# Counting edges in groups of seven tiles instead of four

## The chip, the cores and the metric

The kernel runs on one core of one Trainium2 chip. The metric is the device time of one execution in microseconds; smaller is better. The engines are named as the profile names them: PE (the matrix engine; its weight loads are PEld), DVE (vector), ACT (scalar), POOL (general purpose) and SP (DMA queues). A name with a q behind it, as DVEq, is the sequencer of that engine, which computes addresses, loads registers and takes branches.

## The reference

One layer of a graph network on 1250 nodes with 768 features, beside an attention with random features, and behind both a mixture of eight experts. What matters here is the graph part: an aggregation over 41250 directed edges, sorted by destination.

```
edge_index = jnp.stack([src, dst])                   # 41250 edges, sorted by dst
msg = relu(x[src]) + 1e-7
alpha = segment_softmax(msg * t, dst, 1250)          # per destination and feature
agg = segment_sum(msg * alpha, dst, num_segments=1250)
z = relu(batchnorm((agg + x) @ W1 + b1)) @ W2 + b2
```

## The kernel before

The message of an edge depends on its source alone. So numerator and denominator of the softmax are products of a 1250 x 1250 matrix of edge counts, CT (source by destination), with exp(msg) and msg*exp(msg). The kernel builds CT first (the stage that is changed) and multiplies by it afterwards (`aggregate`, L1712).

**The stage.** The edges lie in 324 tiles of 128. Destinations are cut into NB = 25 blocks of DB = 50; a block's edges are contiguous, since they are sorted. For each tile the kernel makes two one-hot matrices: `ohl` (128 edges x 128, where the source lies within its row of 125) and `ohk` (128 edges x 500, ten rows of sources times 50 destinations). One matmul `ohl^T x ohk` (L1706) adds the tile's counts into a PSUM bank, 128x500. A tile that lies across the edge of two blocks is taken in both; edges outside the block match no column of `ohk`.

**Groups.** Tiles are taken in groups of GT = 4, one group to a turn of a hardware loop, and a block takes as many groups as cover its tiles: the number is computed on the chip (L1029 to L1032) and read into registers. There are GT slots of `ohl` and `ohk`. The work of one group:

- DVE (L1309 to L1314) makes `ohk` in every slot, and before it `ohl` in the odd slots. Each waits until the matmul of this slot in the group before has ended (s_ohf).
- ACT (L850 to L856) makes `ohl` in the even slots by two operations: a distance |low - column| for each of them first (`dist`, L852), then relu(1 - distance) (L856), which waits for the slot. A distance waits only for the `ohl` that used its buffer before.
- PE (L1702 to L1706) takes the tiles in order; it waits for s_oh (DVE) at each, and for s_od (ACT) at the even ones.

**Turn of a block.** Ahead of each block's loop PE, ACT and DVE each load two registers for a later block (L453, L454; none is left to load at the last blocks). PE opens the block's bank with a matmul of zeros (L1700) and closes it with a small one (L1707). ACT copies the counts of the block before into CT after its own loop (L803). Banks 4 to 7 are used in turn.

**Between them.** ACT also makes exponentials ahead of blocks 5 and 12 (L822, L826) and a rounded product ahead of 9 and 17 (L833), DVE a product ahead of 7 and 15 (L1301); POOL prepares messages beside all this (L643, L645, L655, L657). The order is written out by hand in each engine's program. The first `aggregate` waits for all 25 copies.

Of the kernel before, what the change touches and what calls it, by code (L numbers as in the profile page):

```python
# [12 lines left out]
BF16, FP16, I32 = mybir.dt.bfloat16, mybir.dt.float16, mybir.dt.int32  # L13
# [20 lines left out]
def build(nc, x, src, dst, t, W1, b1, gamma, beta, mean, var, W2, b2, Wq, Wk, Wv, Wo, proj,  # L34
# [12 lines left out]
    BANKS = [(0, 512), (512, 1024), (1024, N)]  # L47
    E = src.shape[0]
    ET = 324
    GT = 4  # L50
    EG = -(-ET // GT)
    EW = ET + GT
    NB = 25
# [3 lines left out]
    HC = HID // 128  # L57
    HALF = D // 2
    NE, _, FH = w1.shape
    FC = FH // 128  # L60
    SB = 17
# [6 lines left out]
    with ctx:  # L68
        def sem(name):
            return ctx.enter_context(nc.semaphore(name))  # L70
# [132 lines left out]
        r_w = Region(O_W, ARENA)  # L203
# [10 lines left out]
        r_w = Region(O_W, ARENA)  # L214
        ohk = r_w("ohk", [128, GT, BLK * DB], BF16)
        ohl = r_w("ohl", [128, GT, 128], BF16)
        dist = r_w("dist", [128, GT // 2, 128], BF16)
        r_v = Region(O_V, O_V + 3 * 9216)
        r_c = Region(O_C, O_C + 50016)
        woh = [r_v("woh0", [128, K, HALF], F32R), r_c("woh1", [128, K, HALF], F32R)]  # L220
# [13 lines left out]
        r_w = Region(O_W, ARENA)  # L234
# [65 lines left out]
        def bank(i):  # L300
            return PS[:, 512 * i:512 * (i + 1)]
# [76 lines left out]
        s_od = sem("s_od")  # L378
        s_ab = sem("s_ab")
# [72 lines left out]
        def turn_load(eng, b):  # L452
            return (eng.value_load(limi[0:1, NB + b:NB + b + 1], min_val=b + 1, max_val=(b + 1) * EG),  # L453
                    eng.value_load(limi[0:1, 2 * NB + b:2 * NB + b + 1], min_val=-b * EG * GT, max_val=ET))  # L454

        def turns_of(eng):

            begin, turn = 0, turn_load(eng, 0)
            for b in range(NB):
                end, offset = turn  # L460
                if b + 1 < NB:
                    turn = turn_load(eng, b + 1)
                yield b, begin, end, offset
                begin = end

        def first_tile(n, offset):
            return nc.s_assert_within(n * GT + offset, 0, ET - 1,
                                      skip_runtime_bounds_check_because="a block's groups begin at its first tile and end within GT - 1 of its last")
# [215 lines left out]
        def _(act):  # L684
# [116 lines left out]
            def put_counts(b):  # L801
                act.wait_ge(s_cn, b + 1)
                nc.scalar.activation(CT[0:P, :, DB * b:DB * b + DB], bank(4 + b % 4)[0:P, 0:BLK * DB].rearrange("p (s n) -> p s n", s=BLK),  # L803
                                     ACT.Copy).then_inc(s_cs, 1)
# [10 lines left out]
            def exponentials(c):  # L815
                if c >= K:
                    return
                u = c % 2
                if c >= 1:
                    act.wait_ge(s_ep, c)  # L820
                act.wait_ge(s_ms, c + 1)
                nc.scalar.activation(Ef[0:P], msg[0:P, u], ACT.Exp, bias=mbias[0:P, :], scale=tb[0:P, :]).then_inc(s_ex, 1)  # L822
                if c >= 2:
                    act.wait_ge(s_sum, 2 * (c - 1))
                act.wait_ge(s_ex, c + 1)
                nc.scalar.activation(parts[u][0][0:P], Ef[0:P], ACT.Copy).then_inc(s_eh, 1)  # L826

            def weighted(c):
                if c >= K:
                    return  # L830
                u = c % 2
                act.wait_ge(s_mm, c + 1)
                nc.scalar.activation(parts[u][2][0:P], msg[0:P, u], ACT.Copy).then_inc(s_mh, 1)  # L833
# [1 line left out]
            act.wait_ge(s_prd, STAB_D)  # L835
            act.wait_ge(s_ow, 2 * BLK)

            act.sem_inc(s_od, GT // 2)
            for b, begin, end, offset in turns_of(nc.scalar):
                if b == 1:  # L840
                    for i in range(2):
                        act.wait_ge(s_rs[i], 16 * BLK)
                if b in (5, 12):
                    exponentials(b // 12)
                if b in (9, 17):
                    weighted(b // 17)

                with act.Fori(begin, end) as n:
                    tile = first_tile(n, offset)
                    for i in range(GT // 2):  # L850
                        act.wait_ge(s_od, n * (GT // 2) + i + 1)
                        nc.scalar.activation(dist[:, i, :], minus[:, 0:128], ACT.Abs, bias=elow[:, bass.ds(tile + 2 * i, 1)]).then_inc(s_ab, 1)  # L852
                    for i in range(GT // 2):
                        act.wait_ge(s_ab, n * (GT // 2) + i + 1)
                        act.wait_ge(s_ohf, n * GT + 2 * i + 1)
                        nc.scalar.activation(ohl[:, 2 * i, :], dist[:, i, :], ACT.Relu, bias=ones[:, 0:1], scale=-1.0).then_inc(s_od, 1)  # L856
                if b >= 1:
                    put_counts(b - 1)
# [586 lines left out]
        def _(pe):  # L1445
# [250 lines left out]
            for b, begin, end, offset in turns_of(nc.tensor):  # L1696
                if b >= 4:
                    pe.wait_ge(s_cs, b - 3)
                counts = bank(4 + b % 4)[:, 0:BLK * DB]
                nc.tensor.matmul(counts, zeros[:, 0:128], zeros[:, 0:BLK * DB], start=True, stop=False, skip_group_check=True)  # L1700
                with pe.Fori(begin, end) as n:
                    for u in range(GT):  # L1702
                        if u % 2 == 0:
                            pe.wait_ge(s_od, (n + 1) * (GT // 2) + u // 2 + 1)
                        pe.wait_ge(s_oh, n * GT + u + 1)
                        nc.tensor.matmul(counts, ohl[:, u, :], ohk[:, u, :], start=False, stop=False, skip_group_check=True).then_inc(s_ohf, 1)  # L1706
                nc.tensor.matmul(counts[:, 0:2], zeros[:, 0:128], zeros[:, 0:2], start=False, stop=True, skip_group_check=True).then_inc(s_cn, 1)  # L1707
# [143 lines left out]
            with pe.Fori(1, SB // 2) as i:  # L1851
                for u in range(2):
                    n = i * 2 + u
# [36 lines left out]
```

## Time and profile before

| what | value |
|---|---|
| median of three runs | 1468.87 us (1468.16 to 1472.9) |
| the profiled execution, its own time | 1474.43 us |
| its span in the profile | 1472.2 us |
| busy: PE, DVE, ACT, POOL | 84%, 54%, 37%, 17% |
| mean granted PE clock | 0.927 of full speed |
| the counting stage, first block's opening matmul to first aggregate | 592.9 to 795.3 us |

Busy shares are means over many stages and say little of this one: the stage is 14% of the span. The clock column of a window is the share of full speed (2.4 GHz) that PE was granted in it; 0.5 would be 1.2 GHz throughout.

### The profile page before, as it was taken

How to read it: one execution, taken by the hardware profiler on the slowest of the kernel's cores; microseconds unless marked ns; L12 is line 12 of the kernel's file. 1: busy time of each engine (PE TensorE's matmuls, PEld its weight loads, DVE VectorE, ACT ScalarE, POOL GpSimd, SP SyncE). 2: the span in 40 equal slices, each digit the busy share in tenths (PEclk: the TensorE clock that was granted, in tenths of full speed). 3: DMA queues.
4: the chain of work that ended last, by engine and by line, in shares of the span. 5: the costliest groups of instructions: out<-in, count | busy, mean ns of one | idle time of the engine just before them, and what ended most of it. 6: DMA issues, size and time to landing. Idle time of an engine off the chain costs nothing.

```text
span 1472.2 us, 21561 instructions
## 1 busy us (share of the span) xinstructions
PE 1238.8 (84%) x6938; PEld 991.0 (67%) x6938; DVE 799.3 (54%) x1442; ACT 539.3 (37%) x1096; POOL 249.9 (17%) x153
## 2 busy tenths in 40 slices
PE   2599999999999899676778999799989995677870
PEld 2487878787878688122224888688889995566750
DVE  5834343535353656778885776401143553777752
ACT  1242424242424322587775121113132321454530
POOL 0010101001010100401120362000000000566543
PEclk9699999999999999798879999999999996799995
DMA  5101010101000123200000000012120212888845
GB/s 150 33 1 33 0 32 0 32 0 33 0 0 10 63 96 110 62 0 18 1 18 0 18 18 0 22 54 86 43 85 0 88 49 89 288 279 290 282 151 162
DMA packets 88074, 99.29 MB, mean 67 GB/s; under 512 B 5376, under 2 KB 79566, under 8 KB 88031
## 3 DMA queue, kind: packets, MB, share of 16 engines
q1 hardware_dynamic: 81815, 86.61, 18.3%
q0 software_dynamic: 2960, 8.62, 1.9%
q10 hardware_dynamic: 3256, 3.51, 0.7%
q8 instruction: 25, 0.41, 0.1%
q14 instruction: 18, 0.15, 0.0%
HBM read 83.85 MB, written 14.86 MB: 67 GB/s over the span
## 4 chain that ended last, share of the span: by engine, by line
PE 70%; DVE 11%; issue 6%; ACT 6%; DMA 4%; SPq 1%; DVEq 1%; ACTq 1%; POOL 1%; POOLq 0%
PE PS L1495 14%; PE PS L1720 9%; PE PS L1758 8%; PE PS L1738 8%; PE PS L1706 6%; PE PS L1819 4%; PE PS L1574 4%; PE PS L1522 3%; DVE w12l L1395 3%; PE PS L1675 3%; PE PS L1541 2%; PE PS L1564 2%; DMA rtile<-in_x_dram 2%; ACT w12h L918 2%; PE PS L1836 1%
## 5 line engine op out<-in xcount | busy, mean ns | idle before, releaser
L1706 PE MATMUL PS<-ohk,ohl 128*128 128x500 bf16 x400 | 137.2, 451 | 30.6 <-DVE ohk L1313 16.4
L1313 DVE TENSOR_SCALAR ohk<-plus,ekey 128x500 bf16<-128x500 f16 x400 | 137.4, 372 | 37.6 <-PE PS L1706 25.7
L1706 PEld LDWEIGHTS PS<-ohk,ohl 128*128 128x128 bf16 x400 | 40.5, 101 | 124.9 <-DVE ohk L1313 113.3
L1495 PE MATMUL PS<-XTh,wh 128*128 128x512 f32 (+1 forms) x324 | 121.5, 375 | 3.3 <-DVE wl L1083 3.3
L1495 PE MATMUL PS<-XTl,wh 128*128 128x512 f32 (+1 forms) x324 | 119.8, 370 | 0.0
L1495 PE MATMUL PS<-XTh,wl 128*128 128x512 f32 (+1 forms) x324 | 119.4, 369 | 0.0
L667 POOL DMA_INDIRECT xg<-xn_scratch,tok x17 | 44.4, 2612 | 372.2 <-DVE tok L1144 349.7
L1395 DVE TENSOR_TENSOR w12l<-w12raw,w12h 128x3072 fp32r<-128x3072 f32 x17 | 88.9, 5227 | 20.1 <-ACT w12h L918 20.1
L1758 PE MATMUL PS<-w2h,hth 128*125 128x384 f32 x240 | 82.8, 345 | 4.8 <-DVE htl L1353 4.8
L856 ACT ACTIVATE ohl<-dist,ones 128x128 bf16<-128x128 bf16 x200 | 73.8, 392 | 27.6 <-PE PS L1706 26.7
L1758 PE MATMUL PS<-w2l,hth 128*125 128x384 f32 x240 | 81.8, 341 | 0.0
L1758 PE MATMUL PS<-w2h,htl 128*125 128x384 f32 x240 | 81.8, 341 | 0.0
L852 ACT ACTIVATE dist<-minus,elow 128x128 bf16<-128x128 f16 x200 | 69.3, 393 | 29.1 <-issue 24.6
L782 ACT ACTIVATE qe<-PS,qbias 125x256 f32<-125x256 f32 x120 | 46.5, 480 | 82.8 <-DVE qbias L1222 82.8
L1353 DVE TENSOR_TENSOR htl<-HT,hth 128x1500 fp32r<-128x1500 f32 x20 | 34.3, 1721 | 76.9 <-ACT hth L894 76.9
L628 POOL CAST wh<-wraw 128x2304 fp32r<-128x2304 f32 x5 | 10.5, 2106 | 368.8 <-PE PS L1495 368.8
L1495 PEld LDWEIGHTS PS<-XTh,wh 128*128 128x128 f32 x324 | 62.2, 192 | 14.7 <-issue 3.7
L676 POOL TENSOR_TENSOR w3l<-w3raw,w3h 128x1536 fp32r<-128x1536 f32 x17 | 62.5, 3674 | 47.3 <-DVE w3h L1417 47.3
L1495 PEld LDWEIGHTS PS<-XTh,wl 128*128 128x128 f32 x324 | 62.2, 192 | 8.1
L1495 PEld LDWEIGHTS PS<-XTl,wh 128*128 128x128 f32 x324 | 62.2, 192 | 7.3
L1541 PE MATMUL PS<-kp,V 125*65 125x256 f32 x240 | 59.0, 383 | 5.0 <-DVE V L1209 5.0
L741 ACT ACTIVATE kp<-PS,kneg 125x256 f32<-125x256 f32 x120 | 46.5, 482 | 41.1 <-DVE kneg L1179 41.1
(310 smaller groups left out, 2927.7 us busy)
## 6 DMA issues: line engine op xcount, KB each, us to landing
w12raw<-in_L_ffn_w_dram SPq DMA_DIRECT2D x34, 768.0 KB, 7.7
w3raw<-in_L_ffn_w_dram SPq DMA_DIRECT2D x17, 768.0 KB, 9.2
w1raw<-in_L_gnn_W_dram SPq DMA_DIRECT2D x12, 384.0 KB, 3.7
w2raw<-in_L_gnn_W_dram SPq DMA_DIRECT2D x8, 576.0 KB, 4.8
rtile<-in_x_dram SPq DMA_DIRECT2D x4, 937.5 KB
res_scratch<-rtile SPq DMA_DIRECT2D x20, 187.5 KB
msg<-in_x_dram SPq DMA_DIRECT2D x6, 625.0 KB
xn_scratch<-xn SPq DMA_DIRECT2D x10, 375.0 KB
```

The costliest lines, as they stand in the source:

```text
L676: nc.gpsimd.tensor_tensor(w3l[u][:], w3raw[u][:], w3h[u][:].bitcast(F32), ALU.subtract).then_inc(s_f3, 1)
L852: nc.scalar.activation(dist[:, i, :], minus[:, 0:128], ACT.Abs, bias=elow[:, bass.ds(tile + 2 * i, 1)]).then_inc(s_ab, 1)
L856: nc.scalar.activation(ohl[:, 2 * i, :], dist[:, i, :], ACT.Relu, bias=ones[:, 0:1], scale=-1.0).then_inc(s_od, 1)
L1313: nc.vector.tensor_scalar(ohk[:, u, :], plus[:, 0:BLK * DB], ekey[:, bass.ds(tile + u, 1)], float(-BLK * DB * b), ALU.subtract, ALU.is_equ ...
L1395: nc.vector.tensor_tensor(w12l[u][:], w12raw[u][:], w12h[u][:].bitcast(F32), ALU.subtract).then_inc(s_fl, 1)
L1495: ins = nc.tensor.matmul(where[:, 0:c1 - c0], w[:, n, k, :], xt[:, k, c0:c1], start=(k == 0 and w is wh and xt is XTh), stop=(k == K - 1 a ...
L1541: nc.tensor.matmul(where, V[0:P, b, a, :], kp[0:P, a, b, :], start=(b == 0), stop=False)
L1574: ins = nc.tensor.matmul(bank(0)[0:P, 130 * u + 65 * a:130 * u + 65 * a + 65], qpT[v % 2][:, u, a, c, :], ctxs[:, a, c, :], start=(c == 0) ...
L1706: nc.tensor.matmul(counts, ohl[:, u, :], ohk[:, u, :], start=False, stop=False, skip_group_check=True).then_inc(s_ohf, 1)
L1720: ins = nc.tensor.matmul(PS[:, 1536 * n + c0:1536 * n + c1], parts[u][q][0:P, s, :], CT[0:P, s, c0:c1], start=(s == 0 and q == high), stop ...
L1738: ins = nc.tensor.matmul(PS[:, 1536 * u + c0:1536 * u + c1], w[:, u, k, :], q[:, k, c0:c1], start=(k == 0 and w is w1h and q is XTh), stop ...
L1758: ins = nc.tensor.matmul(bank(u)[0:P, 0:HALF], q[u][:, k, :], w[h][:, k, :], start=(k == 0 and i == 0), stop=(k == HC - 1 and i == 2))
```

## The change

GT goes from 4 to 7. The number of stationary slots that ACT makes gets a name, SC = (GT + 1) // 2 = 4, and takes the place of GT // 2 in the size of `dist`, in ACT's loops and in the counts of the semaphore s_od on both sides. So a group has seven slots: ACT makes `ohl` in slots 0, 2, 4 and 6, DVE in 1, 3 and 5, and DVE makes all seven `ohk`.

```diff
-    GT = 4
+    GT = 7
+    SC = (GT + 1) // 2
     EG = -(-ET // GT)
     EW = ET + GT
...
-        dist = r_w("dist", [128, GT // 2, 128], BF16)
+        dist = r_w("dist", [128, SC, 128], BF16)
...
-            act.sem_inc(s_od, GT // 2)
+            act.sem_inc(s_od, SC)
...
-                    for i in range(GT // 2):
-                        act.wait_ge(s_od, n * (GT // 2) + i + 1)
+                    for i in range(SC):
+                        act.wait_ge(s_od, n * SC + i + 1)
                         nc.scalar.activation(dist[:, i, :], minus[:, 0:128], ACT.Abs, bias=elow[:, bass.ds(tile + 2 * i, 1)]).then_inc(s_ab, 1)
-                    for i in range(GT // 2):
-                        act.wait_ge(s_ab, n * (GT // 2) + i + 1)
+                    for i in range(SC):
+                        act.wait_ge(s_ab, n * SC + i + 1)
                         act.wait_ge(s_ohf, n * GT + 2 * i + 1)
                         nc.scalar.activation(ohl[:, 2 * i, :], dist[:, i, :], ACT.Relu, bias=ones[:, 0:1], scale=-1.0).then_inc(s_od, 1)
...
                         if u % 2 == 0:
-                            pe.wait_ge(s_od, (n + 1) * (GT // 2) + u // 2 + 1)
+                            pe.wait_ge(s_od, (n + 1) * SC + u // 2 + 1)
                         pe.wait_ge(s_oh, n * GT + u + 1)
```

## Rows read from the trace of the kernel before

**Rows 1.** Groups of instructions by line, stretch 592 to 795: busy us, mean ns | idle before.

```profile
L1313 DVE TENSOR_SCALAR ohk<-plus,ekey 128x500 bf16<-128x500 f16 x400 | 137.4, 372 | 37.6 <-PE PS L1706 25.7 <-issue 10.4
L1706 PE MATMUL PS<-ohk,ohl 128*128 128x500 bf16 x400 | 137.2, 451 | 30.6 <-DVE ohk L1313 16.4 <-ACT ohl L856 12.2
L856 ACT ACTIVATE ohl<-dist,ones 128x128 bf16<-128x128 bf16 x200 | 73.8, 392 | 27.6 <-PE PS L1706 26.7
...
L1312 DVE TENSOR_SCALAR ohl<-plus,elow 128x128 bf16<-128x128 f16 x200 | 58.7, 294 | 0.5
```

**Rows 2.** Chain that ended last, 795 to 900, in order of time: start, us, what.

```profile
794.66 0.60 ACT CT L803
...
795.30 104.93 PE PS L1720 x544
```

**Rows 3.** Windows by block: length, busy PE, PEld, DVE, ACT, POOL, clock, DMA, GB/s.

```profile
732.44:746.25 13.81, 7.29 (x18) 1.95 (x19) 13.52 (x30) 7.89 (x23) 11.24 (x12) 0.68 0.16 48
746.25:753.99 7.74, 6.57 (x18) 2.07 (x19) 5.06 (x20) 5.15 (x15) 0.00 (x0) 0.69 0.00 0
753.99:760.86 6.87, 5.06 (x19) 1.73 (x19) 5.72 (x26) 5.92 (x19) 0.00 (x0) 1.00 0.00 1
...
768.50:776.47 7.97, 5.96 (x18) 1.72 (x19) 6.20 (x27) 6.35 (x20) 0.00 (x0) 1.00 0.00 1
...
783.31:788.87 5.56, 4.91 (x18) 1.66 (x19) 5.56 (x25) 5.29 (x16) 0.00 (x0) 1.00 0.00 0
...
592.90:795.30 202.40, 146.08 (x450) 45.43 (x450) 165.56 (x601) 153.42 (x427) 36.67 (x37) 0.85 0.06 17
```

**Rows 4.** Timeline of DVE in one block: start, us, engine, line (x2: two back to back).

```profile
753.56 0.35 DVE L1313 TENSOR_SCALAR ohk<-plus,ekey 128x500 bf16<-128x500 f16 x1 [1.16 <-PE PS L1706]
753.83 0.25 DVE L1312 TENSOR_SCALAR ohl<-plus,elow 128x128 bf16<-128x128 f16 x1
...
753.99 0.60 DVE L1313 TENSOR_SCALAR ohk<-plus,ekey 128x500 bf16<-128x500 f16 x2
...
754.51 0.25 DVE L1312 TENSOR_SCALAR ohl<-plus,elow 128x128 bf16<-128x128 f16 x1
754.67 0.66 DVE L1313 TENSOR_SCALAR ohk<-plus,ekey 128x500 bf16<-128x500 f16 x2
...
755.25 0.25 DVE L1312 TENSOR_SCALAR ohl<-plus,elow 128x128 bf16<-128x128 f16 x1
...
760.39 0.35 DVE L1313 TENSOR_SCALAR ohk<-plus,ekey 128x500 bf16<-128x500 f16 x1 [1.15 <-PE PS L1706]
```

**Rows 5.** Timeline of ACT in the same block.

```profile
752.89 0.69 ACT L852 ACTIVATE dist<-minus,elow 128x128 bf16<-128x128 f16 x2 [0.70 <-issue]
754.19 0.69 ACT L852 ACTIVATE dist<-minus,elow 128x128 bf16<-128x128 f16 x2
...
758.21 0.57 ACT L803 ACTIVATE CT<-PS 125x500 fp32r<-125x500 f32 x1
...
759.47 0.69 ACT L852 ACTIVATE dist<-minus,elow 128x128 bf16<-128x128 f16 x2 [0.70 <-issue]
```

**Rows 6.** Timeline of PE: a block at half clock, and the turn to the next.

```profile
746.64 6.21 PE L1706 MATMUL PS<-ohk,ohl 128*128 128x500 bf16 x16
...
752.69 0.17 PE L1707 MATMUL PS<-zeros 128*128 128x2 bf16 x1
...
753.99 0.38 PE L1700 MATMUL PS<-zeros 128*128 128x500 bf16 x1 [1.14 <-issue]
...
754.32 1.15 PE L1706 MATMUL PS<-ohk,ohl 128*128 128x500 bf16 x4
```

**Rows 7.** One line's instructions (L453): ns min/median/max of DVE's sequencer.

```profile
L453 DVEq TENSOR_LOAD <-limi x25: 300/310/1554, 587.6 to 781.3; - x25
```

**Rows 8.** Timeline: DVE beside POOL.

```profile
740.31 3.50 DVE L1312 TENSOR_SCALAR ohl<-plus,elow 128x128 bf16<-128x128 f16 x1
740.33 3.43 POOL L645 TENSOR_SCALAR msg<-msg 125x1280 f32<-125x1280 f32 x1
```

## The prediction

> **What bounds the kernel now.** I read three views. The chain that ended last comes first, to see whether the stage lies on the path. It does: the aggregation starts 0.04 us after the last copy of counts and then runs on PE without a gap [rows 2], so each microsecond that the stage loses is one that the kernel loses. What POOL and SP prepare for the aggregation is ordered by semaphores within the stage and moves with it; I expect nothing behind it to wait for a clock of its own.
>
> The groups by line say who works in the stage. There are 400 counting matmuls, 400 `ohk`, 200 `ohl` from DVE and 200 from ACT [rows 1]. 400 over 25 blocks is 16 tiles, or four groups, per block. PE's 137 us of busy time is no measure of its load, since a record of 0.38 us overlaps the next; the reader is to look at starts.
>
> So the timeline of one undisturbed block decides. DVE goes from one operation straight into the next, and has no gap until the block ends; its `ohl` starts 0.16 us ahead of what follows (753.83 to 753.99), two `ohk` take 0.52 (753.99 to 754.51), or 0.58 across the end of a group (754.67 to 755.25) [rows 4]. A group is 0.16 + 0.52 + 0.16 + 0.58 = 1.42 us. From block to block it is 760.39 - 753.56 = 6.83, which is 4 x 1.42 and 1.15 for the turn, in which DVEq loads two registers, each 0.31 us and register work behind it [rows 4, 7]. The releaser written beside that gap is PE, but the tile in question was free long before; it is the loads. The table by block confirms it: nine blocks with neither a lower clock nor other work take 6.73 to 7.20, 6.91 on average (the one from 753.99 is shown), and the block ahead of no load takes 5.56 = 4 x 1.39 [rows 3].
>
> ACT is close behind. One of its operations takes 0.39 us and two in a row 0.69, so operations start 0.30 apart; a group that is not held up takes 1.30 (752.89 to 754.19), so 0.10 is the loop's end; from the copy to the next block's first distance it is 1.26 (758.21 to 759.47) [rows 1, 5]. Free of waits it would need 16 x 0.30 + 3 x 0.10 + 1.26 = 6.36 per block.
>
> **What the change does.** First, how many groups. The rounding in the kernel gives two groups of seven for a block that touches 8 to 14 tiles. The sixteen slots now prove only that no block touches more than 16. 41250 edges in 25 blocks are 12.9 tiles each, and a block begins somewhere inside a tile. I therefore counted in the reference's own edges, which are fixed: 22 blocks touch 14 tiles and three touch 13, none 15. So each block runs two groups, 14 tiles in place of 16: 350 matmuls, 350 `ohk` and 150 `ohl` on DVE, and on ACT 200 distances and 200 `ohl`, as many as before (8 and 8 per block either way).
>
> DVE, per block: two `ohk` less (0.52), two `ohl` less (0.32), two loop ends less (0.12): 0.96. A group of seven is 3 x 0.16 + 6 x 0.26 + 0.32 = 2.36, the block 2 x 2.36 + 1.15 = 5.87 in place of 6.83.
>
> The Trainium skill, "VectorE: DVE Perf Modes", the section on the TRN2 errata, has 58 cycles and the elements over the acceleration at 0.96 GHz. Its estimate is 0.19 us for an `ohk` at four elements per cycle and 0.09 for an `ohl`, and would make the first two terms 0.57 instead of 0.84. The trace does not agree with these (0.26 and 0.16 between starts) [rows 4], so the rows stand.
>
> ACT, per block: the same 16 operations, one loop end in place of three: 16 x 0.30 + 0.10 + 1.26 = 6.16. So ACT becomes the slower of the two and sets the pace of an undisturbed block. It has nothing to wait for: a distance waits for ACT's own `ohl` of the group before, and an `ohl` for a slot that PE took a group, 2.5 us, earlier. That the first `ohl` now stands behind four distances instead of two costs nothing in the steady state, as ACT runs ahead of PE.
>
> PE: at full clock four tiles fit into 1.15 us [rows 6], fourteen and the turn (0.17 + 1.14 + 0.33, from the closing matmul to the first tile) stay under 6.16. At half clock sixteen tiles take 6.21, 0.39 each [rows 6], and PE is the bound: two tiles less give 0.8.
>
> What stalls the stage also counts. Eight blocks are longer because of other work (10.83, 10.66, 9.76, 8.61, 9.97, 10.09, 7.84 and 13.81; the last is the row shown [rows 3]); together they hold 26 us above eight times 6.91. The worst kind is a DVE operation that lasts as long as one of POOL: 3.50 beside 3.43 [rows 8]; it is there because the two hold each other up, and the change takes away neither. But with seven slots PE can go on for up to three tiles more, some 1.1 us at 0.36 each, out of what DVE had ready, and DVE, 0.3 us per block faster than ACT, has the time to get ahead. Bounds: 0 and 1.1 us per disturbed block; I take 0.5, nearer to zero, since ACT's own additions in four of these blocks are on the engine that now sets the pace.
>
> **The sum** (the profiled execution, stage of 202.4 us):
> - nine undisturbed blocks at full clock, 6.91 to 6.2: 6.4
> - the block at 768.50, which is 7.97 at full clock because the three engines hold each other up at a depth of four slots [rows 3]: 1.2 (bounds 0 and 1.8)
> - four blocks that only a lower clock makes longer (7.58 to 7.74, as the one at 746.25 [rows 3]): 4 x 0.8 = 3.2
> - the first block: 0.8; the last two, 5.56 against ACT's 16 x 0.30 + 0.10 and 0.5 for the copy = 5.4: 0.4 together
> - eight disturbed blocks: 8 x 0.7 and 8 x 0.5 = 9.6
>
> That is 21.6, and I take 21: 1472.2 to 1451 in the span. The profiled execution took 1474.43, 5.6 above the median of 1468.87; the stage does not depend on that difference, so the median goes to 1448.
>
> **Rivals.**
> *DVE stays the bound throughout, and its stalls are covered by the deeper ring.* For it: DVE has the stalls, which in total make it the busier engine (166 against 153 us in the stage [rows 3]). Against it: 5.87 is less than 6.16 wherever nothing is disturbed. It gives 23 x 0.96 + 0.4 for the last two and 8 x 0.7 for cover, about 28: 1441.
> *ACT sets the pace and nothing is covered.* ACT's stops in blocks 5, 9, 12 and 17 are then added to 6.16 and DVE's stalls still reach PE. 6.4 + 0.8 + 0.4 + 8 x 0.6 gives 12.4, with nothing at the lower clock: 1456.
> *The clock falls (the other side).* Below full speed the granted clock already shows in ten or so blocks, mostly in or behind a stall, as the 0.69 at 746.25 behind the block of 13.81 [rows 3]. With ACT as the pace, PE stands idle from a block's last tile to the next one's first for some 2.5 us in place of 1.8. If PE then had 1.2 GHz in every block, it would need 14 x 0.39 + 0.17 + 1.14 + 0.5 = 7.3 per block; 23 x 7.3 + 2 x 6.1 + 26 of disturbances is 206, 4 above today: 1473. It gets slower than today only if the clock is low in over nine tenths of the stage. Against it: PE's share of the time is nearly the same (14 tiles in 6.2 us, 16 in 6.9).
> The Trainium skill, "TensorE: Matmul & The Clock Gate", Part 1, has the clock fall to half after PE was idle, and counts this against any schedule that makes PE wait in bursts. Its two levels are those of the rows; what sets it off here no row shows.
> *The change does not do what it says:* a block that needs three groups costs another 2.36 us. If all did, the stage would be 35 us longer (1504). The count of tiles excludes it, unless the rounding on the chip goes otherwise; two groups are then still right for 14/7.
>
> **How the numbers follow.** Chances: the forecast 0.60 (own range 1443 to 1453), DVE the bound 0.12, nothing covered 0.18, a lower clock in many blocks 0.08 (half of it not faster than today), more groups 0.01, the rest 0.01. A difference of 0.3%, 4.4 us, is about what a measurement of this kernel can tell from none. Faster by more than that: all of the first three and a third to a half of the fourth, 0.93. The range reaches from the bound on DVE's side to beyond the uncovered case, 1440 to 1459.
>
> **What the profile will show.** Right: 350 counting matmuls; DVE's group of seven at 2.36 us with idle time behind it; ACT's operations 0.30 us apart from a block's first to its copy, 4.9 us later, and the next block's first 6.2 after this one's; undisturbed blocks of 6.2. Wrong: undisturbed blocks below 6.1 or above 6.5, a mean clock in the stage well below today's 0.85, `ohl` that wait for PE, disturbed blocks that are as long as today.

## The result and the profile after

The changed kernel takes 1427.29 us (median of four, 1426.39 to 1429.59) beside 1470.88 of the kernel before on the same chip. The ratio is 0.9706, with a 95% interval of 0.968 to 0.9731: 43 us less, twice the predicted 21, and below the stated range. The direction was right and the size was not. In two of the runs below one execution was far slower than the others (4649 and 1587 us); the ratios leave it out.

The gain sits where the change is. The stage, again from the first opening matmul to the first aggregate, went from 202.40 us to 162.19, 40.2 less. The profiled spans differ by 46.9; most of the remaining 6.7 lies in the expert stage, which the change does not touch and which varies by itself (last section).

The windows of the whole stage and of some blocks in the kernel after; columns as in [rows 3]:

```profile
592.81:755.00 162.19, 113.65 (x401) 41.16 (x401) 141.09 (x501) 140.30 (x427) 40.69 (x37) 0.88 0.07 21
```

```profile
614.40:622.93 8.53, 6.02 (x16) 1.95 (x17) 8.39 (x22) 6.15 (x20) 5.36 (x5) 0.70 0.00 1
...
682.46:687.54 5.08, 3.64 (x16) 1.53 (x17) 4.20 (x19) 5.01 (x18) 0.00 (x0) 1.00 0.01 2
...
705.79:714.39 8.60, 5.97 (x17) 1.73 (x17) 8.43 (x21) 6.66 (x23) 8.51 (x12) 0.63 0.17 49
...
728.04:733.50 5.46, 3.65 (x17) 1.54 (x17) 4.59 (x21) 5.39 (x19) 0.00 (x0) 1.00 0.00 0
```

Two things are to be seen. Undisturbed blocks take 5.1 to 6.0 us (5.08 and 5.46 here, about 5.5 on average), where 6.2 was forecast: the scalar engine does not set the pace at 6.16. And the blocks in which POOL holds DVE up are still long (8.60; it was 13.81 in [rows 3], but part of its stall now falls into the next block, at 8.44). The mean clock rose from 0.85 to 0.88.

The groups of the stage, as in [rows 1]:

```profile
L1314 DVE TENSOR_SCALAR ohk<-plus,ekey 128x500 bf16<-128x500 f16 x350 | 120.2, 384 | 22.2 <-PE PS L1707 17.6 <-issue 4.3
L1707 PE MATMUL PS<-ohk,ohl 128*128 128x500 bf16 x350 | 104.3, 432 | 26.6 <-DVE ohk L1314 15.7 <-ACT ohl L857 9.9
L857 ACT ACTIVATE ohl<-dist,ones 128x128 bf16<-128x128 bf16 x200 | 65.9, 388 | 11.8 <-PE PS L1707 11.5
...
L1313 DVE TENSOR_SCALAR ohl<-plus,elow 128x128 bf16<-128x128 f16 x150 | 43.0, 287 | 0.5 <-issue 0.3
```

The counts are those of the prediction: 350, 350, 150 and 200. But DVE's idle time in front of an `ohk` fell from 37.6 to 22.2 us, and that of ACT in front of an `ohl` from 27.6 to 11.8 [rows 1]. The prediction had left DVE's gaps at the turns as they were.

DVE's timeline across one block, to be read beside [rows 4]:

```profile
727.18 0.35 DVE L1314 TENSOR_SCALAR ohk<-plus,ekey 128x500 bf16<-128x500 f16 x1 [0.88 <-PE PS L1707]
...
731.27 0.60 DVE L1314 TENSOR_SCALAR ohk<-plus,ekey 128x500 bf16<-128x500 f16 x2
...
732.75 0.35 DVE L1314 TENSOR_SCALAR ohk<-plus,ekey 128x500 bf16<-128x500 f16 x1 [0.87 <-PE PS L1707]
```

From block to block it is 5.57, where 5.87 was worked out. The work inside is as forecast (727.18 to the last start at 731.53 is 4.35; the prediction's 2 x 2.36 less the 0.32 at the end is 4.40). The gap is not: 0.87 in place of 1.15. It differs from turn to turn; added up over all 24 turns of the stage, DVE's gaps ahead of a block's first `ohk` are 25.3 us in the kernel before and 14.6 in the kernel after. ACT shows the same, more strongly:

```profile
689.77 1.26 ACT L857 ACTIVATE ohl<-dist,ones 128x128 bf16<-128x128 bf16 x4
...
690.94 0.57 ACT L804 ACTIVATE CT<-PS 125x500 fp32r<-125x500 f32 x1
...
691.57 1.28 ACT L853 ACTIVATE dist<-minus,elow 128x128 bf16<-128x128 f16 x4
```

From the copy to the next distance it is 0.63 us, where [rows 5] have 1.26, and the block takes 5.3. Behind 7 of the 22 copies that loads follow it is still 1.27 or more, each time in a block that is long because of other work or a lower clock.

The reason stands in the sequencers' rows. First those of ACT in the kernel before, at the turn behind the copy of [rows 5] (ns min/median/max, start):

```profile
L848 ACTq COMPARE_BRANCH  x1: 40/40/40, 758.0 to 758.0; - x1
L453 ACTq TENSOR_LOAD <-limi x1: 280/280/280, 758.1 to 758.1; - x1
...
L454 ACTq SEQ_ASSERT  x1: 18/18/18, 759.1 to 759.1; - x1
```

and those of the kernel after, at the turn shown above:

```profile
L849 ACTq COMPARE_BRANCH  x1: 40/40/40, 690.0 to 690.0; - x1
L454 ACTq TENSOR_LOAD <-limi x1: 278/278/278, 690.2 to 690.2; - x1
...
L455 ACTq SEQ_ASSERT  x1: 18/18/18, 691.2 to 691.2; - x1
```

The loads take as long as before, 1.0 us for both. But in the kernel before they begin 0.1 us ahead of the copy (758.21), and in the kernel after 0.8 us ahead of it (690.94), while ACT still executes one-hots that were already handed to it. So the loads lie beside work. DVE's branch out of the loop, in the kernel before and in the kernel after:

```profile
L1307 DVEq COMPARE_BRANCH  x1: 50/50/50, 758.8 to 758.8; - x1
```

```profile
L1308 DVEq COMPARE_BRANCH  x1: 50/50/50, 731.1 to 731.1; - x1
```

It is 0.1 us ahead of the last `ohk` in the kernel before (758.90), and 0.4 ahead of it in the kernel after (731.53). From the branch to the next block's first `ohk` it is 1.6 us in both (to 760.39 and to 732.75). The "turn" that I had priced as a constant is a sequencer's work minus its lead.

### The profile page after: what moved, and what is told of

Read it like the earlier page. It is cut to its first block, busy times and chain, and to the rows that moved or that the text cites. A ratio compares the mean times of both kernels' runs of the same rounds, so it can differ in the third digit from the quotient of the medians.

```text
span 1425.3 us, 20861 instructions
## 1 busy us (share of the span) xinstructions
PE 1203.1 (84%) x6888; PEld 983.7 (69%) x6888; DVE 774.1 (54%) x1342; ACT 526.2 (37%) x1096; POOL 260.5 (18%) x153
## 4 chain that ended last, share of the span: by engine, by line
PE 68%; DVE 9%; issue 8%; ACT 5%; DMA 5%; SPq 1%; ACTq 1%; DVEq 1%; POOL 1%; POOLq 0%
PE PS L1496 14%; PE PS L1721 10%; PE PS L1759 9%; PE PS L1739 8%; PE PS L1707 4%; PE PS L1575 4%; PE PS L1523 3%; PE PS L1820 3%; PE PS L1676 3%; PE PS L1542 2%; PE PS L1565 2%; DMA rtile<-in_x_dram 2%; ACT w12h L919 2%; DVE w12l L1396 1%; DVE ohk L1314 1%
## 5 line engine op out<-in xcount | busy, mean ns | idle before, releaser
L1314 DVE TENSOR_SCALAR ohk<-plus,ekey 128x500 bf16<-128x500 f16 x350 | 120.2, 384 | 22.2 <-PE PS L1707 17.6
L1707 PE MATMUL PS<-ohk,ohl 128*128 128x500 bf16 x350 | 104.3, 432 | 26.6 <-DVE ohk L1314 15.7
L668 POOL DMA_INDIRECT xg<-xn_scratch,tok x17 | 47.9, 2818 | 367.2 <-DVE tok L1145 350.0
L1707 PEld LDWEIGHTS PS<-ohk,ohl 128*128 128x128 bf16 x350 | 36.3, 104 | 91.1 <-DVE ohk L1314 67.8
L677 POOL TENSOR_TENSOR w3l<-w3raw,w3h 128x1536 fp32r<-128x1536 f32 x17 | 65.5, 3853 | 39.3 <-DVE w3h L1418 39.3
L853 ACT ACTIVATE dist<-minus,elow 128x128 bf16<-128x128 f16 x200 | 63.4, 388 | 19.2 <-issue 18.6
L857 ACT ACTIVATE ohl<-dist,ones 128x128 bf16<-128x128 bf16 x200 | 65.9, 388 | 11.8 <-PE PS L1707 11.5
L1739 PE MATMUL PS<-XTh,w1h 128*128 128x512 f32 (+1 forms) x216 | 54.0, 358 | 9.1 <-issue 8.5
```

Source lines behind the costliest of these rows:

```text
L677: nc.gpsimd.tensor_tensor(w3l[u][:], w3raw[u][:], w3h[u][:].bitcast(F32), ALU.subtract).then_inc(s_f3, 1)
L1314: nc.vector.tensor_scalar(ohk[:, u, :], plus[:, 0:BLK * DB], ekey[:, bass.ds(tile + u, 1)], float(-BLK * DB * b), ALU.subtract, ALU.is_equ ...
L1739: ins = nc.tensor.matmul(PS[:, 1536 * u + c0:1536 * u + c1], w[:, u, k, :], q[:, k, c0:c1], start=(k == 0 and w is w1h and q is XTh), stop ...
```

## The experiments

The stage's length is given beside each time; it leaves out the spread of the expert stage. But it comes from one traced execution of each kernel. Measured against the kernel before, stage and median agree within 0.5 to 5.4 us, so a difference of 2 or 3 us between two stages is not clear of the noise.

| kernel | tiles per block | slots of lead | ACT's order | stage us | median us | ratio to before (95%) |
|---|---|---|---|---|---|---|
| before | 16 | 4 | 2 + 2 | 202.4 | 1470.9 | 1 |
| two groups per loop turn | 16 | 4 | 2 + 2 | 201.4 | 1467.1 | 0.9976 (0.9959 to 0.9994) |
| groups of eight | 16 | 8 | 4 + 4 | 180.0 | 1446.9 | 0.9836 (0.9811 to 0.986) |
| after, lead 4, pairs | 14 | 4 | 2 + 2 | 178.5 | 1448.1 | 0.9829 (0.9796 to 0.9861) |
| after, pairs | 14 | 7 | 2 + 2 | 164.8 | 1431.5 | 0.973 (0.9701 to 0.9758) |
| after, lead 4 | 14 | 4 | 4 + 4 | 205.6 | 1471.2 | 0.9997 (0.9979 to 1.0015) |
| after, lead 6 | 14 | 6 | 4 + 4 | 175.5 | 1442.0 | 0.979 (0.9757 to 0.9823) |
| **after** | 14 | 7 | 4 + 4 | 162.2 | 1427.3 | 0.9706 (0.968 to 0.9731) |

The slots are used in turn, as a ring. "Slots of lead" is the number of slots that count as free at the start (the first credit that PE gives on s_ohf): DVE and ACT may fill a tile's slot only when PE is done with the tile so many places before. It is a lead over PE, and not the lead of a sequencer over its own engine, which the section above is about. "2 + 2" is two distances and then two one-hots of ACT, "4 + 4" four and four. The medians come from several chips; the ratios are each to runs of the kernel before on the same chip.

**Groups of eight.**

```diff
-    GT = 7
+    GT = 8
```

> Groups of eight tiles: two groups per block as in the changed kernel, but 16 tiles as in the kernel before. Theory A (vector engine sets the pace, and what counts is its operations plus the gap at a block's turn): 16 x 0.26 + 8 x 0.16 + 2 x 0.06 = 5.56 us of work and a turn of 1.15 us if the gap depends on the last slot being one with both one-hots (slot 7 is), so 6.7 per block: 4 us less than before, about 1466; with a turn of 0.88 us 6.4 per block and about 1459. Theory B (the depth of the ring and the fewer loop turns make the gain, not the tiles left out): most of the 43 us stays, about 1435 to 1440.

1446.9, stage 180.0: between the two, and both theories missed. Sixteen tiles with eight slots already give more than half of the gain, without a tile less. The gap at DVE's turn shows that it is not the last slot's one-hots that make it long:

```profile
747.55 0.35 DVE L1314 TENSOR_SCALAR ohk<-plus,ekey 128x500 bf16<-128x500 f16 x1 [0.71 <-PE PS L1707]
...
753.78 0.35 DVE L1314 TENSOR_SCALAR ohk<-plus,ekey 128x500 bf16<-128x500 f16 x1 [0.70 <-PE PS L1707]
```

0.70, with a last slot that has both one-hots, as the kernel before has with 1.15. What is left to explain it is the lead in slots, or ACT's order; the runs below separate the two.

**ACT in pairs.**

```diff
-                    for i in range(SC):
-                        act.wait_ge(s_od, n * SC + i + 1)
...
-                    for i in range(SC):
-                        act.wait_ge(s_ab, n * SC + i + 1)
...
+                    for h in range(0, SC, 2):
+                        for i in range(h, h + 2):
+                            act.wait_ge(s_od, n * SC + i + 1)
...
+                        for i in range(h, h + 2):
+                            act.wait_ge(s_ab, n * SC + i + 1)
```

> The changed kernel, but the scalar engine makes two distances and two one-hots, and again two and two, in place of four and four; the same operations on every engine. Theory A (with four in a row the scalar engine's sequencer passes its last wait over a microsecond before the engine is done, and the register loads of the next block hide behind it): the scalar engine's gap from the copy of counts to the next distance goes back from 0.64 to 1.26 us, its block to about 6.0, it becomes the pace, and the time rises by 8 to 13 us, to 1435 to 1440. Theory B (the scalar engine's order has nothing to do with the gain): 1427, no change.

1431.5, stage 164.8, 2.6 more than after. The mechanism is there: the gap behind ACT's copy is 1.21 or more at every turn but those with other work of ACT or without loads, most undisturbed blocks take 5.7 to 6.1 us, near the predicted 6.16, and DVE waits more within blocks (8.7 us in place of 3.8, over the stage). But it costs 2.6 us of the stage and 4.2 of the time, with 95% intervals of the ratios that overlap, and not 8 to 13: the nine disturbed blocks are together about 4.3 us shorter than in the kernel after. That ACT catches up in them what it lacks in the others is my reading and not tested. So ACT's pace, which my prediction made the bound, would have been worth only a small part of the miss.

**Other halves to the engines.**

```diff
-    SC = (GT + 1) // 2
+    SC = GT // 2
...
-                        if u % 2:
+                        if u % 2 == 0:
                             nc.vector.tensor_scalar(ohl[:, u, :], plus[:, 0:128], elow[:, bass.ds(tile + u, 1)], None, ALU.is_equal)
```

(and ACT and PE with slots 1, 3 and 5.)

> Groups of seven, but the vector engine makes the four even stationary one-hots and the scalar engine the three odd ones. Theory A (vector engine sets the pace): two more one-hots per block, 0.32 us, and a last slot with both one-hots, so that the turn is 1.15 in place of 0.88 us: 0.6 us more per block, 1441; without an effect of the last slot 1434. Theory B (the scalar engine sets the pace, as predicted): it has twelve operations per block in place of sixteen, 1.2 us less, and the time falls to 1415 or less.

1434.9 (ratio 0.9765, 0.9732 to 0.9798), stage 166.1. DVE has 50 operations more, 0.16 us each by [rows 4]: 8 us. The kernel is 7.6 slower; in its trace DVE is busy 8.7 us longer, waits 3.2 us less inside the blocks (0.6 in place of 3.8), and the stage is 3.9 longer. ACT has 100 operations less (one distance and one one-hot per group), and theory B's gain of 12 us or more does not come. Of the two engines it is DVE that mostly sets the pace in the changed kernel, and there is again no effect of the last slot (the gaps at the turns add up to 13.5 us, 14.6 in the kernel after).

**One register load less per turn.** Here the count of groups up to a block is a constant of the program, which holds for these edges alone.

```diff
-            return (eng.value_load(limi[0:1, NB + b:NB + b + 1], min_val=b + 1, max_val=(b + 1) * EG),
+            return (2 * (b + 1),
```

> The changed kernel, but the number of groups up to each block is a constant of the program (two more per block, as the reference's edges have it), and only the offset is loaded into a register: one load less per turn on three engines. Theory A (the turn's gap is register loads, and the vector engine is the pace, the scalar engine 0.25 us behind it): the vector engine's gap falls from 0.88 to about 0.4 us, the scalar engine's pace of 5.3 us takes over, 6 us less, 1421. Theory B (the gap is a wait for a slot): no change, 1427.

1413.9 (0.9621, 0.9595 to 0.9646), stage 148.0: 14.2 us less than after, which is 0.62 on each of the 23 turns with loads, and about 0.6 is what lies on DVE between the start of one load and that of the next. The profile names PE as the releaser at DVE's turn, but it is the load that the gap goes with. ACT lost its load too (its gap is 0.47 in most turns), so that it did not take over as the bound, which I had overlooked.

**Loop turns alone.** The kernel before, whose loop takes slots 0 to 3 twice in a turn.

```diff
     GT = 4
+    UG = 2
+    GG = UG * GT
...
-                    for u in range(GT):
-                        dve.wait_ge(s_ohf, n * GT + u + 1)
+                    for g, u in [(g, u) for g in range(UG) for u in range(GT)]:
+                        dve.wait_ge(s_ohf, (n * UG + g) * GT + u + 1)
```

> The kernel before, four slots in the ring, but eight tiles to a turn of the loop (slots 0 to 3 twice), so that a block has two loop turns as in the run with groups of eight; 16 tiles, the same operations. Theory A (what shortens the vector engine's gap at a block's turn is that its sequencer can be further ahead when more slots are free, and the ring's depth is what counts): only the loop ends go, 0.06 us each, the gap stays near 1.15 us, and the time is 1465 to 1468. Theory B (the number of loop turns is what counts, whatever the depth): the same 1447 as with groups of eight.

1467.1, stage 201.4: half of the loop ends are worth 1 us of stage, and DVE's gap stays:

```profile
760.40 0.35 DVE L1316 TENSOR_SCALAR ohk<-plus,ekey 128x500 bf16<-128x500 f16 x1 [1.20 <-PE PS L1709]
...
767.19 0.35 DVE L1316 TENSOR_SCALAR ohk<-plus,ekey 128x500 bf16<-128x500 f16 x1 [1.18 <-PE PS L1709]
```

With as many loop turns and tiles as the groups of eight and half their slots, it is 21 us of stage slower than they are. The depth makes the difference, perhaps together with ACT's order (4 + 4 there).

**Both groups of seven in one loop turn.** The same edit on the changed kernel.

> The changed kernel with seven slots and both groups of a block in one loop turn of 14 tiles (the group counts are computed for 14). Theory A: the loop end in the middle of a block goes (0.06 us on the vector engine), and its sequencer reaches the loads a little earlier; 0.1 to 0.25 us per block, 1422 to 1425. Theory B (loop turns as such cost much): half of the loop turns go, as from before to the changed kernel, and the gain is 10 us or more.

1425.7 (0.9705, 0.9684 to 0.9727), stage 160.0, 2.2 less than after, which is within the noise: loop ends are worth little here as well.

**POOL's maximum left out, before and after.** Both leave out the maximum with zero that POOL takes of the messages.

```diff
-                nc.gpsimd.tensor_scalar(msg[0:P, u], msg[0:P, u], 0.0, None, ALU.max).then_inc(s_ms, 1)
+                pool.sem_inc(s_ms, 1)
```

> The kernel before, without POOL's maximum with zero on all six message chunks (part of the computation is left out), three of which run in the counting stage and hold the vector engine up for 3.4 us each. Either theory: about 10 us less, 1460.

> The changed kernel, without the same POOL maximum (the same part of the computation is left out). Theory A (the vector engine is the pace, so a deeper ring covers little of what holds it up): the same 10 us less as in the kernel before, 1417. Theory B (seven slots let PE go on for three more tiles, 1.1 us per stall): 7 us less, 1420, so that the change is worth 3 us less without these stalls.

1461.8 (0.9934, 0.9909 to 0.9959) and 1419.1 (0.9649, 0.9623 to 0.9676), 8 us less in both. In the stage it is 11.2 us less before (191.2) and 9.5 after (152.7), for three stalls; that would be 0.56 us of each covered by the deeper ring. But 1.7 us between single executions is within the noise, and the medians show no difference at all. So the runs do not tell the two theories apart, and the 0.5 us of the prediction is neither shown nor excluded.

**Lead cut to four.** Seven slots, but a slot is filled only when PE is done with the tile four before.

```diff
-            pe.sem_inc(s_ohf, GT)
+            pe.sem_inc(s_ohf, 4)
```

> The changed kernel with the ring cut back to four: PE's first credit of free slots is 4 in place of 7, so that the vector and the scalar engine fill a tile's slot only when PE is done with the tile four before; still seven slots in memory and 14 tiles. Theory A (the gain is the sum of two things, two tiles less per block and a ring that lets the sequencers run ahead of PE): the gaps at the turns and the small waits for PE come back, about 20 us, and what stays is the two tiles: 1444 to 1450. Theory B (the two tiles and the two loop turns are nearly all): 1430 or less.

1471.2, stage 205.6: nothing is left of the gain, although two tiles per block are gone. The gain is less than theory A gives, and its groups show a second fault:

```profile
L1314 DVE TENSOR_SCALAR ohk<-plus,ekey 128x500 bf16<-128x500 f16 x350 | 127.2, 390 | 60.9 <-PE PS L1707 52.6 <-issue 7.3
L1707 PE MATMUL PS<-ohk,ohl 128*128 128x500 bf16 x350 | 122.0, 475 | 48.9 <-ACT ohl L857 28.7 <-DVE ohk L1314 19.0
```

PE waits 28.7 us for ACT's `ohl`, which now stand behind four distances, and DVE 52.6 us for PE, since it may not go on meanwhile.

**Lead four, ACT in pairs.** Both edits, to take that fault away.

> Ring cut back to four, and the scalar engine's operations in pairs (two distances, two one-hots) as in the kernel before: the two tiles less are then nearly the only thing left of the change. Theory A (vector engine as the pace: two tiles and two loop ends are 0.96 us per block, the gap at the turn stays 1.15, and the fault of the last run was four distances ahead of the first one-hot in a shallow ring): 23 x 0.96 less than before, 1446 to 1452. Theory C (with a ring of four the two tiles are worth nothing, since waits round the ring set the pace and not the vector engine's operations): 1465 or more.

1448.1, stage 178.5: as theory A has it. This kernel differs from the one before by two tiles per block and the loop ends, and by four buffers of `dist` in place of two. Its stage is 23.9 us shorter and its median 26.2; 25 x 0.96, the prediction's price for DVE, is 24.0. The estimate from the Trainium skill, "VectorE: DVE Perf Modes", TRN2 errata, would have given 25 x 0.69 = 17; the run sides with the rows. DVE's idle time in front of `ohk` is that of the kernel before (37.5, it was 37.6), and with seven slots and nothing else changed it falls. First the kernel with lead four and pairs, then the one with pairs and the full lead:

```profile
L1315 DVE TENSOR_SCALAR ohk<-plus,ekey 128x500 bf16<-128x500 f16 x350 | 120.2, 377 | 37.5 <-PE PS L1708 31.4 <-issue 4.9
```

```profile
L1315 DVE TENSOR_SCALAR ohk<-plus,ekey 128x500 bf16<-128x500 f16 x350 | 120.8, 385 | 26.6 <-PE PS L1708 21.9 <-issue 4.3
```

The gap at DVE's turn, one row of each; over all 24 turns these gaps add up to 25.7 us with lead four and to 14.1 with lead seven, while DVE's waits inside the blocks stay the same (8.4 and 8.7):

```profile
748.18 0.35 DVE L1315 TENSOR_SCALAR ohk<-plus,ekey 128x500 bf16<-128x500 f16 x1 [1.23 <-PE PS L1708]
```

```profile
732.83 0.35 DVE L1315 TENSOR_SCALAR ohk<-plus,ekey 128x500 bf16<-128x500 f16 x1 [0.87 <-PE PS L1708]
```

**Lead six.** The first credit is 6.

> The changed kernel with a first credit of 6 in place of 7 free slots. Theory A (a ring of four is too short for the time from filling a slot to its matmul's end, and beyond some depth there is nothing left to gain): six slots are 2.1 us of work, enough; within 8 us of the changed kernel, 1428 to 1435. Theory D (each slot is worth the same, a third of 44 us per slot): 1441.

1442.0, stage 175.5: 13 us for a single slot. My expectation was wrong and the rival's 1441 was right in number, though hardly in reason: with ACT in pairs three slots together are worth 13.7 (178.5 to 164.8). DVE's gaps at the turn are 1.1 to 1.38 in the undisturbed blocks of this run, as long as in the kernel before or longer; over all turns they are 23.8 us in place of 14.6, and the waits inside the blocks 8.0 in place of 3.8:

```profile
735.41 0.35 DVE L1314 TENSOR_SCALAR ohk<-plus,ekey 128x500 bf16<-128x500 f16 x1 [1.36 <-PE PS L1707]
...
741.74 0.35 DVE L1314 TENSOR_SCALAR ohk<-plus,ekey 128x500 bf16<-128x500 f16 x1 [1.36 <-PE PS L1707]
```

The trace shows what the missing slot does. With a credit of six the last tile of a group may be filled only when PE is done with the first tile of the same group, and that tile needs ACT's first `ohl`, which stands behind four distances. In the block ahead of the second gap above, ACT's `ohl`, PE's first matmul, DVE's sequencer at the last `ohk`, and its branch:

```profile
738.97 1.34 ACT L857 ACTIVATE ohl<-dist,ones 128x128 bf16<-128x128 bf16 x4
```

```profile
739.49 0.38 PE L1707 MATMUL PS<-ohk,ohl 128*128 128x500 bf16 x1 [0.96 <-DVE ohk L1314]
```

```profile
L1314 DVEq FUSED_REGOPS  x1: 57/57/57, 739.9 to 739.9; - x1
L1308 DVEq COMPARE_BRANCH  x1: 50/50/50, 740.1 to 740.1; - x1
```

The first `ohl` ends at 739.36, the matmul runs from 739.49 to about 739.88, and DVE's sequencer goes on at 739.9. Its branch comes 0.1 us behind the start of the last `ohk` (740.03), where it stands 0.4 ahead in the kernel after. DVE itself has no gap there; what it loses is the lead of its sequencer, and so all of the loads show at the turn. In the undisturbed blocks of the kernel after, the matmul that frees the last slot ends more than 1 us ahead of the last `ohk`; in the kernel before it is 0.6 to 0.8, and with lead four and pairs 0.4 to 0.6.

**A version that beats both.** Both groups in one loop turn, and a block's end and offset in one integer, so that a turn loads one register on each engine. It holds for any edges whose offset stays within 512.

```diff
+                chain(nc.vector.scalar_tensor_tensor(out=limf[0:1, 2 * NB:3 * NB], in0=limf[0:1, NB:2 * NB], scalar=1024.0,
+                                                     in1=limf[0:1, 2 * NB:3 * NB], op0=ALU.mult, op1=ALU.add))
+                chain(nc.vector.tensor_scalar(limf[0:1, 2 * NB:3 * NB], limf[0:1, 2 * NB:3 * NB], 512.0, None, ALU.add))
...
+            both = eng.value_load(limi[0:1, 2 * NB + b:2 * NB + b + 1], min_val=1024 * (b + 1), max_val=1024 * (b + 1) * EG + 1023)
+            return (both >> 10, (both & 1023) - 512)
```

> The kernel with both groups of a block in one loop turn, and the end of a block's groups and its offset packed into one integer on the chip, so that a turn loads one register instead of two and splits it by shift and mask; the whole computation. Theory A (the turn costs its loads on the sequencer): the load costs 0.5 us, the splitting 0.1 to 0.15, so 0.35 us less on 23 turns against the run with one loop turn per block at 1426: 1416 to 1419. Theory B (another engine takes over): 1424 to 1426.

1417.0, ratio 0.9622 (0.9597 to 0.9647), stage 152.4, 7.6 less than with one loop turn and two loads, 0.33 on each of 23 turns, as expected.

## Why the prediction was wrong

**Right:** that the stage lies on the path and passes its gain on; two groups of seven in every block (350 matmuls); the price of DVE's operations and loop ends, 0.96 per block (24.0 against 23.9 in the run with lead four and pairs; that it fits to 0.1 is luck, since its median gives 26.2); that POOL's stalls stay; no loss of clock. The 0.5 us by which the ring was to cover each of eight disturbed blocks is not shown by any run.

**The step that failed** is the price of a block's turn. I read 1.15 us of gap on DVE and 1.26 on ACT, found rightly that these are register loads, and carried both over as constants: "6.83, which is 4 x 1.42 and 1.15 for the turn", "16 x 0.30 + 0.10 + 1.26 = 6.16". What shows as a gap is the part of the sequencer's work that its lead over the engine does not hide, and the lead depends on the edit: on how far ahead slots are free, and on how many operations stand behind the last wait. The gap became 0.87 on DVE and 0.63 on ACT. In the same place I let a ring of seven bring only cover for stalls. By the runs, taken in this order, the stage's 40.2 us are:
- 23.9 for two tiles and two loop ends per block, with lead and order unchanged;
- 13.7 for the lead of seven in place of four (ACT in pairs: 178.5 to 164.8), most of it, 11.6, gaps of DVE at the turns;
- 2.6 for ACT's four and four (164.8 to 162.2), which is within the noise. The order of the steps matters: with a lead of four, four and four costs 27.1 (178.5 to 205.6).

DVE's own account agrees: from the kernel before to the kernel after its busy time falls by 24.5 us (165.6 to 141.1), its gaps at the turns by 10.7 (25.3 to 14.6) and its waits inside the blocks by 4.8 (8.6 to 3.8), 40.0 in all.

The sum of the prediction was 21.6, so it is 18.6 short. For the first item it held 16.4 in place of 23.9, because ACT at 6.16 was to be the pace (6.91 - 6.2 per undisturbed block, where 6.91 - 5.5 came). For the second it held 5.2 in place of 13.7: 4 as cover of stalls, and 1.2 for one block in which the engines held each other up. The third it did not have. Both of the large shares, 7.5 and 8.5 us, go back to the two constants.

**The rivals.** The likeliest of them in hindsight is the one at 0.12, DVE as the bound throughout. The run with halves exchanged speaks for it, and its 1441 still was too high, because it used the same constant for the turn. The clock did not fall: 0.88 in place of 0.85. It was below full speed in ten of the 25 blocks, where it had been in twelve, and of the four that only a lower clock had made longer three ran at full clock. The range was set by cases that all shared this one constant, and so none of them could reach 1427.

**Left open:** what limits the lead of DVE's sequencer in the kernel after, where slots are free early enough and the branch still comes only 0.2 to 0.4 us ahead of the last `ohk` in the undisturbed blocks; and how much of a stall the deeper ring covers.

## What to carry to other kernels

A gap behind a loop is not a price: look at when the sequencer's loads start beside the engine's last operations, and ask how the edit changes its lead (slots that are free early, operations behind the last wait). When a ring is lengthened, price the lead as well as the work; and keep the ring at least as long as the burst in which a supplier delivers. Here ACT's burst serves a group of seven tiles: with a lead of six 13.3 us of stage were lost, and with a lead of four everything that two tiles less had gained. In this loop register loads are work of every engine: one load less per turn was worth 8 to 14 us of stage.

## What the runs showed that I had not expected

A ring of seven slots with a credit of six is 13.3 us slower than with seven (175.5 against 162.2).

The expert stage, the same code in all kernels, took 153.0 us in the profile after and 158.6 in the one before, from the first to the last of its row transposes, and 154 to 160 in others, with no order in it (the kernel after without POOL's maximum has 159.7). Profiled spans that differ by 5 us say nothing of the edit here unless the stage itself is compared. The two rows, before and after:

```profile
L1811 PE MATMUL PS<-ident,xg x102: 270/272/474, 1257.8 to 1416.4; 128*128 128x128 f32 x102
```

```profile
L1812 PE MATMUL PS<-ident,xg x102: 270/272/476, 1216.9 to 1369.9; 128*128 128x128 f32 x102
```
